# Who makes the high halves of the probabilities and the biases of the exponentials

### What does this kernel compute?

```python
def attn(x, Wqkv, Wo):                       # x: layernormed
    qkv = (x @ Wqkv).reshape(B, S, 3, H, HD)
    scores = einsum('bhqd,bhkd->bhqk', q, k) * HD ** -0.5
    scores = where(causal, scores, -1e9)
    a = softmax(scores)
    return einsum('bhqk,bhkd->bhqd', a, v).reshape(B, S, H * HD) @ Wo

def ffn(x, w1, w3, w2):                      # x: layernormed
    # each w: clip(round(w / mean|w|), -1, 1) * mean|w|
    return (silu(x @ w1q.T) * (x @ w3q.T)) @ w2q.T

x = x + attn(layernorm(x), Wqkv, Wo)
x = x + ffn(layernorm(x), w1, w3, w2)
```

### Which lines change?

In every fill ScalarE makes the high halves of heads 0 and 2, VectorE those of heads 1 and 3: 96 each, of which 64 are 512 columns wide and 32 are 256 wide. The biases are made by VectorE, with the same instruction. The lists of all five engines are laid anew. The code:

```diff
@@ GpSimd
-            def bias(s, p, h):
-                both = slice(piece_columns(p, h - 1).start, piece_columns(p, h).stop)
-                pool.wait_ge(score_free, place(s, p, h) + 1)
-                pool.tensor_scalar(exp_bias[:, (NF * s + p) % 2, both], row_max[:, (NF * s + p) % 2, both], -1.0, LOG_UNIT,
-                                   ALU.mult, ALU.add).then_inc(bias_made, 1)
...
-                elif step[0] == "bias":
-                    bias(*step[1:])
@@ VectorE
+            def bias(s, p, h):
+                both = slice(piece_columns(p, h - 1).start, piece_columns(p, h).stop)
+                dve.wait_ge(score_free, place(s, p, h) + 1)
+                dve.tensor_scalar(exp_bias[:, (NF * s + p) % 2, both], row_max[:, (NF * s + p) % 2, both], -1.0, LOG_UNIT,
+                                  ALU.mult, ALU.add).then_inc(bias_made, 1)
...
+                elif step[0] == "bias":
+                    bias(*step[1:])
```

The lists, cut to some stretches. ScalarE (`act`), slots 10 and 11:

```diff
-        exp:10,1,1-3 lin:1,6 gate:1,7 exp:10,2,0-1 gate:1,8 high:10,2,0-1 exp:10,2,2 high:10,2,2 ot:9 exp:10,2,3
-        high:10,2,3 gate:1,9 lin:1,7 exp:11,0,0-1 lin:1,8 exp:11,0,2 inverse:10 gate:1,10 exp:11,0,3 q:12 lin:1,9
...
+        high:10,0,2 gate:1,6 lin:1,5 exp:10,0,3 gate:1,7 lin:1,6 exp:10,1,0 high:10,1,0 exp:10,1,1-3 high:10,1,2
+        exp:10,2,0 lin:1,7 gate:1,8 ot:9 exp:10,2,1 q:12 k:13 high:10,2,0 exp:10,2,2 lin:1,8 gate:1,9 high:10,2,2
```

VectorE (`dve`), slots 11 and 12:

```diff
-        lin:1,8 max:11,0,0-1 inverse:10 max:11,0,2 gate:1,9 max:11,0,3 high:11,0,0-1 lin:1,9 high:11,0,2 max:11,1,0
...
+        high:11,0,1 k:12 max:11,1,0 gate:1,10 lin:1,10 high:11,0,3 max:11,1,1 bias:11,1,1 max:11,1,2-3 bias:11,1,3
```

TensorE (`pe`), the beginning, and the change from the third to the last batch:

```diff
-        xt:0,1 xt:0,0 xt:0,2-3 top_turn:qk top_turn:v q:0 weight_mean:w1 k:0-1 scores:0,0 q:1 scores:0,1 top_turn:wo
-        v:0,0-1 scores:0,2 k:2 v:0,2 q:3 weight_mean:w3 scores:1,0 v:0,3 q:2 scores:1,1 inverse:0 k:3 values:0
...
-        scores:15,0 gate:2,7 lin:2,7 gate:2,8 lin:2,8 scores:15,1 inverse:14 gate:2,9-10 lin:2,9 values:14 lin:2,10
-        scores:15,2 down:2,0-1 inverse:15 down:2,2 values:15 down:2,3 project:3,0-3 gate:3,0-1 lin:3,0-1 gate:3,2-3
+        xt:0,1-2 xt:0,0 top_turn:qk xt:0,3 top_turn:v q:0 weight_mean:w1 k:0-1 scores:0,0 top_turn:wo q:1 v:0,0
+        scores:0,1 v:0,1-2 scores:0,2 q:2-3 v:0,3 scores:1,0 k:2-3 weight_mean:w3 scores:1,1 inverse:0 values:0
...
+        lin:2,5 gate:2,6 lin:2,6 gate:2,7 scores:15,1 lin:2,7 inverse:14 gate:2,8 values:14 gate:2,9 scores:15,2
+        lin:2,8-9 gate:2,10 lin:2,10 inverse:15 down:2,0 values:15 down:2,1 project:3,0-3 down:2,2-3 gate:3,0-1
```

More of the change, by code:

```diff
@@ L87 @@
[L87 to L91, removed]
@@ L102 @@
[L102 to L106, removed]
@@ L107 @@
[L107 to L131, removed]
+        stats_x:0,0-3 weight_round:w1,0-10 stats_x:1,0 low:0,0,0-3 xt:1,0 low:0,1,0 stats_x:1,1 low:0,1,1-3
@@ L139 @@
[L139 to L148, removed]
@@ L154 @@
-        gate:0,10 inverse:6 k:9 exp:7,1,0 lin:0,9 exp:7,1,1-3 ot:6 q:10 lin:0,10 exp:7,2,0-1 high:7,2,0 k:10
-        high:7,2,1 exp:7,2,2-3 high:7,2,2-3 exp:8,0,0-3 norm_x:3,0 inverse:7 exp:8,1,0 ot:7 norm_x:3,1 exp:8,1,1
-        xt:3,0 exp:8,1,2 xt:3,1 exp:8,1,3 exp:8,2,0-1 high:8,2,0 v:2,0 yt:1,0 v:2,1 yt:1,1 high:8,2,1 exp:8,2,2-3
-        high:8,2,2-3 exp:9,0,0 yt:1,2 k:11 exp:9,0,1 yt:1,3 q:11 exp:9,0,2-3 v:2,3 v:2,2 gate:1,0 exp:9,1,0
-        inverse:8 exp:9,1,1 gate:1,1 exp:9,1,2 lin:1,0 norm_x:3,2 exp:9,1,3 gate:1,2 ot:8 lin:1,1 exp:9,2,0
@@ L164 @@
-        ot:10 high:11,2,3 exp:12,0,0-2 inverse:11 exp:12,0,3 q:14 ot:11 exp:12,1,0 q:13 exp:12,1,1-3 exp:12,2,0
-        high:12,2,0 exp:12,2,1-2 v:3,0 high:12,2,1-2 yt:2,0 exp:12,2,3 high:12,2,3 exp:13,0,0 yt:2,1 exp:13,0,1
-        v:3,1 exp:13,0,2-3 yt:2,2 k:15 v:3,2 inverse:12 yt:2,3 v:3,3 exp:13,1,0-1 k:14 exp:13,1,2-3 gate:2,0
-        exp:13,2,0-1 gate:2,1 high:13,2,0-1 exp:13,2,2 high:13,2,2 exp:13,2,3 high:13,2,3 gate:2,2 lin:2,0
-        exp:14,0,0-1 lin:2,1 exp:14,0,2 ot:12 lin:2,2 gate:2,3 exp:14,0,3 q:15 exp:14,1,0 gate:2,4 lin:2,3
@@ L174 @@
-        lin:3,7 gate:3,9 lin:3,8 gate:3,10 lin:3,9-10
+        norm_x:0,0-3 xt:0,2 xt:0,0-1 weight_sum:w1,0 split:0 xt:0,3 split:1 weight_sum:w1,1 split:2 weight_sum:w1,2
+        split:3 weight_sum:w1,3 split:8 q:0 split:4 weight_ternary:w1,0 k:0 weight_ternary:w1,1-3 split:5
+        weight_ternary:w1,4-5 k:1 weight_ternary:w1,6 split:6 weight_ternary:w1,7 split:7 weight_ternary:w1,8
+        exp:0,0,0 weight_ternary:w1,9 exp:0,0,1 high:0,0,0 v:0,0 exp:0,0,2 weight_ternary:w1,10 exp:0,0,3 norm_x:1,0
@@ new lines @@
+        high:0,0,2 q:1 xt:1,0 exp:0,1,0 v:0,2 exp:0,1,1 high:0,1,0 weight_sum:w3,0 exp:0,1,2 v:0,1 exp:0,1,3
+        high:0,1,2 wo_split exp:0,2,0 q:2 high:0,2,0 exp:0,2,1 q:3 norm_x:1,1 exp:0,2,2 xt:1,1 high:0,2,2 exp:0,2,3
+        weight_sum:w3,1 v:0,3 weight_sum:w3,2 exp:1,0,0 weight_sum:w3,3 high:1,0,0 exp:1,0,1 k:2 exp:1,0,2
+        high:1,0,2 exp:1,0,3 weight_ternary:w3,0 k:3 weight_ternary:w3,1 exp:1,1,0 high:1,1,0 exp:1,1,1
+        weight_ternary:w3,2 exp:1,1,2 inverse:0 exp:1,1,3 high:1,1,2 weight_ternary:w3,3-5 exp:1,2,0-1 high:1,2,0
@@ new lines @@
+        weight_ternary:w3,6 ot:0 norm_x:1,2 exp:1,2,2 xt:1,2 high:1,2,2 exp:1,2,3 weight_ternary:w3,7 exp:2,0,0
+        norm_x:1,3 exp:2,0,1 xt:1,3 exp:2,0,2 high:2,0,0 weight_ternary:w3,8 high:2,0,2 exp:2,0,3 inverse:1
+        weight_ternary:w3,9 weight_sum:w2,0 weight_ternary:w3,10 weight_sum:w2,1 exp:2,1,0 high:2,1,0 exp:2,1,1-2
+        high:2,1,2 exp:2,1,3 weight_sum:w2,2-3 exp:2,2,0-1 high:2,2,0 q:4 exp:2,2,2 high:2,2,2 exp:2,2,3 ot:1 q:5
+        exp:3,0,0 high:3,0,0 exp:3,0,1-2 inverse:2 k:5 exp:3,0,3 high:3,0,2 exp:3,1,0 k:4 high:3,1,0 exp:3,1,1-2
@@ new lines @@
+        high:3,1,2 exp:3,1,3 norm_x:2,0 exp:3,2,0-1 norm_x:2,1 ot:2 high:3,2,0 exp:3,2,2 high:3,2,2 exp:3,2,3
+        weight_ternary:w2,0 exp:4,0,0-1 high:4,0,0 q:6 exp:4,0,2 k:6 high:4,0,2 exp:4,0,3 weight_ternary:w2,1
+        inverse:3 ot:3 exp:4,1,0 v:1,0 exp:4,1,1 high:4,1,0 exp:4,1,2 high:4,1,2 weight_ternary:w2,2 exp:4,1,3
+        weight_ternary:w2,3 xt:2,0-1 exp:4,2,0-1 high:4,2,0 yt:0,0-1 k:7 exp:4,2,2 high:4,2,2 exp:4,2,3 yt:0,2-3
+        v:1,1 exp:5,0,0 q:7 exp:5,0,1 v:1,2 exp:5,0,2 high:5,0,0 high:5,0,2 v:1,3 exp:5,0,3 gate:0,0 inverse:4
@@ new lines @@
+        exp:5,1,0 high:5,1,0 exp:5,1,1-2 ot:4 exp:5,1,3 gate:0,1 high:5,1,2 exp:5,2,0 lin:0,0 norm_x:2,2 exp:5,2,1
+        xt:2,2 gate:0,2 exp:5,2,2 high:5,2,0 exp:5,2,3 lin:0,1 high:5,2,2 gate:0,3 lin:0,2 norm_x:2,3 gate:0,4
+        lin:0,3 exp:6,0,0 xt:2,3 exp:6,0,1 gate:0,5 high:6,0,0 lin:0,4 inverse:5 exp:6,0,2 gate:0,6 high:6,0,2
+        exp:6,0,3 exp:6,1,0 gate:0,7 lin:0,5 exp:6,1,1 high:6,1,0 q:8 exp:6,1,2 lin:0,6 norm_x:3,0 exp:6,1,3
+        high:6,1,2 exp:6,2,0-1 lin:0,7 high:6,2,0 gate:0,8 exp:6,2,2-3 high:6,2,2 ot:5 k:8-9 exp:7,0,0-1 q:9
@@ new lines @@
+        high:7,0,0 lin:0,8 exp:7,0,2 gate:0,9 high:7,0,2 exp:7,0,3 exp:7,1,0 high:7,1,0 gate:0,10 exp:7,1,1
+        inverse:6 xt:3,0 lin:0,9-10 exp:7,1,2 high:7,1,2 exp:7,1,3 exp:7,2,0 high:7,2,0 exp:7,2,1 k:10 exp:7,2,2
+        high:7,2,2 q:10 exp:7,2,3 exp:8,0,0 ot:6 high:8,0,0 exp:8,0,1-3 norm_x:3,1 high:8,0,2 inverse:7 exp:8,1,0-1
+        ot:7 high:8,1,0 exp:8,1,2-3 high:8,1,2 v:2,0 exp:8,2,0-1 high:8,2,0 xt:3,1 exp:8,2,2-3 high:8,2,2 exp:9,0,0
+        yt:1,0 v:2,1 exp:9,0,1 yt:1,1 high:9,0,0 exp:9,0,2 v:2,2 yt:1,2 exp:9,0,3 high:9,0,2 v:2,3 yt:1,3 exp:9,1,0
@@ new lines @@
+        q:11 inverse:8 exp:9,1,1 high:9,1,0 k:11 gate:1,0 exp:9,1,2 high:9,1,2 ot:8 exp:9,1,3 exp:9,2,0-1 gate:1,1
+        norm_x:3,2 lin:1,0 xt:3,2 gate:1,2 exp:9,2,2 lin:1,1 high:9,2,0 gate:1,3 exp:9,2,3 high:9,2,2 lin:1,2
+        gate:1,4 norm_x:3,3 exp:10,0,0 lin:1,3 high:10,0,0 exp:10,0,1 xt:3,3 inverse:9 gate:1,5 lin:1,4 exp:10,0,2
+        high:10,0,2 gate:1,6 lin:1,5 exp:10,0,3 gate:1,7 lin:1,6 exp:10,1,0 high:10,1,0 exp:10,1,1-3 high:10,1,2
+        exp:10,2,0 lin:1,7 gate:1,8 ot:9 exp:10,2,1 q:12 k:13 high:10,2,0 exp:10,2,2 lin:1,8 gate:1,9 high:10,2,2
@@ new lines @@
+        exp:10,2,3 exp:11,0,0 k:12 exp:11,0,1 high:11,0,0 exp:11,0,2-3 gate:1,10 high:11,0,2 lin:1,9 exp:11,1,0
+        lin:1,10 high:11,1,0 exp:11,1,1-2 inverse:10 exp:11,1,3 high:11,1,2 q:13 exp:11,2,0-1 high:11,2,0 exp:11,2,2
+        high:11,2,2 ot:10 exp:11,2,3 q:14 exp:12,0,0 high:12,0,0 exp:12,0,1-3 high:12,0,2 exp:12,1,0-1 high:12,1,0
+        exp:12,1,2 high:12,1,2 inverse:11 exp:12,1,3 ot:11 exp:12,2,0-1 v:3,0 exp:12,2,2-3 k:15 high:12,2,2
+        high:12,2,0 k:14 exp:13,0,0 yt:2,0 v:3,1 exp:13,0,1 high:13,0,0 exp:13,0,2 yt:2,1 high:13,0,2 exp:13,0,3
@@ new lines @@
+        yt:2,2 exp:13,1,0 inverse:12 v:3,2-3 yt:2,3 exp:13,1,1 high:13,1,0 exp:13,1,2 q:15 high:13,1,2 exp:13,1,3
+        ot:12 gate:2,0 exp:13,2,0-1 high:13,2,0 exp:13,2,2-3 high:13,2,2 lin:2,0 gate:2,1 exp:14,0,0-1 high:14,0,0
+        gate:2,2 exp:14,0,2 high:14,0,2 lin:2,1 exp:14,0,3 exp:14,1,0 inverse:13 gate:2,3 exp:14,1,1 high:14,1,0
```

(62 more changed lines are left out.)

152 lines of the change are left out of this document (75 added, 77 removed).

### What does the profiler show before the change?

The page is one execution under the profiler, slowest core; times in us unless marked ns, Lnnn a source line. Parts: engine busy times, 40 slices in busy tenths (PEclk is TensorE's granted clock), DMA queues, the critical chain, the costliest instruction groups (busy, mean ns, idle before and its releaser), DMA issues. The chain is left out here.

```text
span 578.0 us, 11518 instructions
## 1 busy us (share of the span) xinstructions
PE 498.8 (86%) x4092; PEld 230.4 (40%) x4092; DVE 424.9 (74%) x1058; ACT 331.5 (57%) x833; POOL 370.6 (64%) x461
## 2 busy tenths in 40 slices
PE   2658835767997999999999998999999999939997
...
DVE  7697878877988798876898986887789883524321
ACT  4878866876765767655357876653477663013320
POOL 3096898866977787865686898673669783322320
PEclk9698975688998999999999999999999999969999
DMA  8729999999689959586568576956583747240001
GB/s 326 266 78 218 180 192 213 207 253 193 132 135 136 182 72 185 75 164 135 137 111 168 93 137 92 199 140 127 92 168 72 144 76 160 80 89 2 0 1 73
DMA packets 224206, 79.52 MB, mean 138 GB/s; under 512 B 213226, under 2 KB 213226, under 8 KB 224148
## 3 DMA queue, kind: packets, MB, share of 16 engines
...
## 5 line engine op out<-in xcount | busy, mean ns | idle before, releaser
L673 POOL TENSOR_TENSOR early<-early 128x512 f16<-128x512 f32 (+1 forms) x192 | 194.7, 1023 | 45.3 <-DVE early L1005 32.2
L781 ACT ACTIVATE early<-early,exp_bias 128x512 f32<-128x512 f32 (+3 forms) x256 | 140.9, 552 | 72.2 <-POOL exp_bias L680 72.1
L1145 PE MATMUL work<-late,w_ternary 128*128 128x512 f16 (+1 forms) x704 | 159.3, 383 | 12.3 <-DMA late<-rows 11.3
L993 DVE CUSTOM_DVE_ANT_0 early<-score_bank,mask,scalars 128x512 f32<-128x512 f32 (+3 forms) x256 | 132.7, 543 | 24.7 <-POOL early L673 16.7
L1005 DVE CAST early<-early 128x512 f16<-128x512 f32 (+1 forms) x148 | 97.8, 675 | 21.7 <-ACT early L781 10.4
L1145 PEld LDWEIGHTS work<-late,w_ternary 128*128 128x128 f16 (+1 forms) x704 | 68.4, 100 | 95.6 <-issue 18.1
L1145 PE MATMUL work<-xt,wqkv_hi 128*128 128x512 f16 x256 | 81.3, 401 | 6.4 <-DMA xt<-rows 4.3
L1308 PE MATMUL work<-w_ternary,late 128*128 128x512 f16 (+1 forms) x352 | 78.1, 379 | 0.2 <-DVE late L1041 0.2
L698 POOL TENSOR_TENSOR late<-late 128x512 f16<-128x512 f32 (+1 forms) x44 | 52.2, 1186 | 37.9 <-ACT late L818 37.0
L811 ACT ACTIVATE late<-work,scalars 128x512 f32<-128x512 f32 (+1 forms) x44 | 29.9, 679 | 40.0 <-PE work L1145 26.3
L1145 PE MATMUL work<-xt,wqkv_lo 128*128 128x512 f16 x128 | 50.8, 397 | 0.0
...
## 6 DMA issues: line engine op xcount, KB each, us to landing
...
```

Of the source, the lines that this page charges most:

```text
L673: pool.tensor_tensor(split_view(s, p, 1, h), raw_view(s, p, h), split_view(s, p, 0, h), ALU.subtract).then_inc(low_done, 1)
L781: last = act.activation(piece, piece, ACT.Exp, bias=bias, accum_out=sums[:, s % 2, at:at + 1])
L993: last = dve.tensor_tensor_reduce(raws[n % RAWS][:, off:off + cols], score_bank[h][:, off:off + cols], mask[:, S - cols:S], scalar(exp_sca ...
L1145: last = pe.matmul(bank, lhs, rhs, start=(n == 0), stop=(n == len(terms) - 1))
```

### How fast was the old version?

| | before |
|---|---|
| median of 3 runs, us | 583.4 (581.24 to 584.58) |
| the profiled execution: time, us | 579.74 |
| the profiled execution: span, us | 578.0 |
| mean granted TensorE clock | 0.941 |
| PE busy, us (share) | 498.8 (86%) |
| DVE busy, us (share) | 424.9 (74%) |
| POOL busy, us (share) | 370.6 (64%) |
| ACT busy, us (share) | 331.5 (57%) |

### What happened to the run time?

Change in run time: -3.2%.

| | before | after |
|---|---|---|
| median, us | 582.75 (4 runs, 581.24 to 584.58) | 563.91 (4 runs, 563.17 to 564.71) |
| the profiled execution: time, us | 579.74 | 564.71 |
| the profiled execution: span, us | 578.0 | 562.9 |
| PE busy, us | 498.8 | 502.1 |
| DVE busy, us | 424.9 | 407.7 |

The kernel after takes 0.9676 of the time (95% interval 0.9643 to 0.9708), 18.8 us less. The traces show 15.1 us of it: the profiled execution of before is 3.0 us shorter than its own median, that of after 0.8 us longer.

A forecast was written before the change was run, and what follows sets the result against it. It took TensorE as the limit late and a chain through four raw buffers early; 9 + 6 = 15 us off, discounted to 13, gave 583.4 - 13 = 570.4 us, forecast 570.5, range 559 to 583.

The forecast's parts named there:

- TensorE is the limit late, and a chain early: TensorE busy 69.8 of 70 us from 410 to 480; from 60 to 130 a chain max, bias, exp, high, low limits.
- where TensorE is full all this is worth nothing: Late stretch, TensorE busy 69.8 of 70 us at full clock: the change was to gain nothing there.
- 9 us from a shorter chain in the early fills: Early fills: scores' waits on row_max (17.6 us) and the inverse's (10.7) shrink by a guessed third, 9 us.
- first 60 us, whose new lists the forecast counted as nothing: Start of the kernel: the new lists of the first 60 us were given no gain.
- The hop of the biases over GpSimd: Biases on GpSimd, behind lows of over 1 us: where ScalarE idled 72 us before exponentials; 96 biases move to VectorE.
- 6 us at the end of the third batch: Two down steps fill a 10.5 us wait before batch 3's first up-projection; less 3 us for probabilities, 6 to 7 remain.
- The casts: 64 casts of 512 columns to ScalarE, 12 of 256 back: about 35 us more there, over 40 less on VectorE.
- The way to the other side, ScalarE too full among the tanh steps: ScalarE's extra 35 us, half holding up TensorE late, about 18 us: 588 us; slower given 0.11.

### Why was the forecast right in direction and size, and where it was not?

The forecast was 570.5 us, as 15 us of gain discounted to 13; the kernel gained 18.8 us (582.75 to 563.91; 17.6 against 581.55, the kernel before timed again beside the experiments). That the sum came near is in part luck: it was 9 us for the early fills and 6 for the end of the third batch, and the runs give 11.5 for the end and 6.2 for all else, one term too large and the other too small. The main cause of the measured gain: the lists and the new division of the casts act together. Half the casts of each fill on ScalarE let the fills' probabilities keep up with a list that puts more of TensorE's other work behind them, and this list fills the wait for the normalised rows at the end of the third batch. The number for the first: with only the high halves divided as before, and everything else new, the kernel takes 584.0 us, 20.1 more than with the change and about what the old kernel takes (581.6). For the second: with only two down steps put back ahead of the last projection it takes 575.4 us, 11.5 more. These two overlap and do not add. New lists with the old division take 592.6 us, the new division with the old lists 593.2 us, both slower than before.

**TensorE is the limit late, and a chain early: right for the kernel before.** From 340 to 410 us of the kernel after, too, TensorE is busy 69.85 of 70 us. But "where TensorE is full all this is worth nothing" was too plain: it holds only while the fills keep up. With the casts back on VectorE, TensorE is busy 61.3 of 70 us from 410 to 480 at 0.95 of its clock, against 64.8 at 0.98 in the kernel after and 69.8 at 1.00 in the kernel before. From 200 us to the first down step of the third batch TensorE idles 18.1, 8.4 and 4.7 us in these three: with the new lists it idles more late, and the casts on ScalarE keep that small.

**9 us from a shorter chain in the early fills: mechanism half right, size too large.** TensorE does idle 11.2 us less in the first 200 us. But 5.4 of them are in the first 60 us, whose new lists the forecast counted as nothing; they come from the lists, as TensorE is busy 40.9 us there with the new lists and the old division of work, 39.95 in the kernel after and 34.5 before. From 60 to 130 us, the stretch from which the forecast read the starving, TensorE idles 0.9 us more, and only from 130 to 200 does it gain, 6.6 us. The lead then shrinks: the first down step of the first batch starts 10.0 us earlier than before (238.8 against 248.8), that of the third 1.3 us earlier (470.8 against 472.1). 3.7 us of new idle time behind the first 200 us, and 5.5 us more of busy time for the same matmuls (1.3 of them by a lower clock, the rest unexplained), take most of the 11.2 back, and where the third batch's up-projections end the kernel after is 1.9 us ahead. Part of both are new waits of 2.0 and 3.3 us for turned rows, ahead of the first up-projections of the second and third batches (0.8 us and none before), at each of which the clock records show 3.4 us at the lower level. In the medians, all but the down steps' place is worth 6.2 us (575.4 against 581.55). The forecast priced idle time in one stretch only. And the wait for the row maxima, from which it drew most, stayed at 17 us (17.6 to 17.1); only that for the inverse went (10.7 to 0.4).

**The hop of the biases over GpSimd: a small part.** The forecast named it as where ScalarE idled 72 us. ScalarE's wait for the biases did fall to 49 us, but with the biases alone back on GpSimd it is 57 us and the kernel takes 568.05 us, 4.1 more than with the change (8.6 where the casts are back too: 592.6 against 584.0). So 15 of the 23 us of the fall came without the biases' move, and the casts set more of this wait than the hop does: with the casts back and the biases on VectorE, it is 92 us. The bias is also dearer on VectorE than the forecast had it: 96 of them take 33.7 us there (64 at 351 ns and 32 at 354), 22.3 on GpSimd.

**6 us at the end of the third batch: the step that failed, by its size.** The forecast gave back 3 to 4 of the 9.7 us, for probabilities that TensorE would await once fewer down steps stood in their shadow. It read only the down steps. The list also puts lin:2,8, lin:2,9, gate:2,10 and lin:2,10 behind the last scores, 7.3 us of matmuls in which the last fill gets ready. In the kernel after, scores:15,2 start at 461.23 us, and the last values at 475.62 with no wait (timeline of PE):

```profile
461.67 3.63 PE L1146 MATMUL work<-late,w_ternary 128*128 128x512 f16 x16
466.63 3.65 PE L1146 MATMUL work<-late,w_ternary 128*85 128x512 f16 x16 [1.34 <-DVE o_sb L1024]
...
470.77 4.92 PE L1309 MATMUL work<-w_ternary,late 128*128 128x512 f16 x22
475.62 0.62 PE L1268 MATMUL work<-early,v_hi 128*32 128x384 f16 x16
```

In the kernel before it was 471.35 to 487.96 us, 16.6 instead of 14.4:

```profile
487.96 0.62 PE L1267 MATMUL work<-early,v_hi 128*32 128x384 f16 x16 [0.66 <-DMA early<-early]
```

So all 9.7 us stayed, and about 2 us of lower clock behind the idle time came on top. That this needs the faster fills is shown by nearly the same end of the list on the old kernel (lin:2,8 stays ahead of the last scores): 581.86 us, no gain, with 6.9 us of new waits for row maxima and the inverse.

**The casts: right in work.** VectorE's casts fell by 42.4 us (97.8 to 55.4; "over 40"), ScalarE's rose by 35.6 (from 17.0, 44 of them 256 columns wide, to 52.6; "about 35"). These sums are not the gain. That the casts paid off by where they stood, between one fill's maxima and the next, is argued from the waits (with them back, GpSimd waits 112 us for casts of VectorE, and TensorE 25.5 instead of 17.1 us for row maxima); no run parts their place from their amount.

**The way to the other side, ScalarE too full among the tanh steps, did not come:** between 200 us and the end of the up-projections TensorE idles 8.4 us, 3.7 more than before, not 18, and 5.3 of the 8.4 are the waits for turned rows, none is put down to ScalarE. The division alone on the old lists shows that the division can cost more than it gives: 11.7 us (593.24 against 581.55). Which wait there ends last was not isolated. Nor was it tried how much of the 20 us of the casts another list for the old division would win back; the old kernel with its own lists, at 581.6 us, is only 2.4 us faster than the run with the casts alone put back.
